# A mixture-of-experts router rebuilt: logits with tokens on partitions, combining weights turned in 32x32 blocks

## The chip, the cores and the metric

The kernel runs on one core of a Trainium2 chip. The metric is the device time of one launch, in microseconds (us). Five engines work side by side, each through its own queue in order: TensorE (PE in the rows; its weight loads are PEld), VectorE (DVE), ScalarE (ACT), GpSimd (POOL) and SyncE (SP), which here issues the DMAs. They wait for each other only through semaphores.

## The reference, cut to what matters

The program is four pairs of attention and feed-forward layers on 1024 tokens (B = 8 batches of P = 128 tokens) of width C = 256. The change lies in the feed-forward layer of the second pair, a mixture of E = 32 experts and a shared one:

```python
logits = x @ gate_weight.T                      # (1024, 32)
scores = softmax(logits, axis=-1)
group_scores = scores.reshape(T, 8, 4).max(axis=-1)
_, group_idx = top_k(group_scores, 3)           # 3 of 8 groups stay
tmp_scores = where(score_mask > 0, scores, 0.0)
topk_weight, topk_idx = top_k(tmp_scores, 6)    # 6 of 32 experts
topk_weight = topk_weight / (topk_weight.sum(-1, keepdims=True) + 1e-20)
combine = zeros((T, E)).at[arange(T)[:, None], topk_idx].add(topk_weight)
for w1, w2, w3, ce in experts:                  # all 32, dense
    h = silu(x @ w1.T) * (x @ w3.T)
    acc = acc + ce[:, None] * (h @ w2.T)
y = acc + silu(x @ sw1.T) * (x @ sw3.T) @ sw2.T # the shared expert
```

Every expert is applied to every token, and its hidden rows are scaled by that expert's column of the combining weights.

## The kernel before, in words

Everything is computed in 32-bit float. Where a product has to be accurate and fast, both operands are split in a high and a low part (LH and LL for the normalised tokens, WH and WL for expert weights, GWH and GWL for the router's), and three products of parts are summed. LH and LL lie with the width on partitions, as [128, 2, 1024].

**Logits (L2013 to L2027).** For each half g of 512 tokens, TensorE forms six products with a 128x32 part of the router's weights as the stationary operand and 512 tokens as the moving one. The result has the 32 experts on partitions. ScalarE copies it to the tile COMBT (L989), and TensorE turns it in eight small transposes (L2026), so that the 128 tokens of a batch lie on partitions and 8 x 32 logits along the row (bank 7 of ps). Four matmuls for another layer's thresholds (L2021, eight records in the trace) stand between.

**Router (VectorE, L1422 to L1486).** Some 45 small operations on [128, 8, 32] find the top three groups and top six experts and form the combining weights in the tile GT. Between them stand expert_up(0), (1), (2) and (3), the products of silu(gate) and up for the first tiles of work (L1493).

**Experts.** A unit of work t is one expert with one half of the tokens. Units 0 to 3 belong to the shared expert's two halves of hidden width and need no combining weight; unit 4 is the first that does. For each unit TensorE does gate_up(t) (L2038: 12 matmuls of 512 columns into two banks), ScalarE the silu (L971), VectorE the product HE (L1493), GpSimd the scaling by the combining weights CE (L732, from unit 4 on), ScalarE the high part HHE (L978), VectorE the low part HLE (L1499; GpSimd at L719 for units 0 to 3), and TensorE down(t) (L2047: 6 matmuls). TensorE's order is written out: gate_up runs ahead of down by two units (..., gate_up(4), down(2), gate_up(5), down(3), gate_up(6), down(4), ...). ScalarE takes silu(5) ahead of the high part of unit 4.

**Combining weights to where they are needed (L2063 to L2068, L998, L559 to L563).** Scaling needs expert e's 1024 weights in every partition. TensorE, behind gate_up(4), waits for GT (comb_ready) and for expert_up(3), transposes GT in eight blocks into banks 2 and 3 (L2066), and then waits (combT_ready) until ScalarE has copied them to COMBT [32, 1024] (L998), since these banks are the next gate_up's. SyncE stores COMBT to DRAM (comb, 32 rows of 4 KB), waits for its arrival, and loads row e into all 128 partitions of CE with one DMA per expert: 512 KB each, four ahead, then one whenever a slot of CE comes free (L571).

Semaphores carry all of this order; nothing is planned by a scheduler.

Of the kernel before, what the change touches and what calls it, by code (L numbers as in the profile page):

```python
# [16 lines left out]
P = 128  # L17
# [59 lines left out]
def build_program(nc, d, out_d):  # L77
    ctx = ExitStack()
    with ctx:
# [168 lines left out]
        ABOVE = rd.put("ABOVE", [P, C], F32)  # L248
        COMBT = rd.put("COMBT", [E, T], F32)
        rt = Region(lt_at)  # L250
# [198 lines left out]
        comb_ready = sem("comb_ready")  # L449
        lgT_psum = sem("lgT_psum")  # L450
        lgT_ready = sem("lgT_ready")
        combT_psum = sem("combT_psum")
        combT_ready = sem("combT_ready")
# [37 lines left out]
        def _(sp):  # L491
# [63 lines left out]
            for j in (4, 5):  # L555
                sp.wait_ge(w_lo, j - 4 + 1)
                load(RAWE[:, j % 4, :], d["moe"][j], raw_loaded[j % 4])

            sp.wait_ge(combT_ready, 1)  # L559
            sp.dma_start(d["comb"], COMBT[:]).then_inc(bounce_stored, 16)  # L560
            sp.wait_ge(bounce_stored, 32)
            for r_ in range(4):
                load(CE[:, r_, :], d["comb"][r_].partition_broadcast(P), ce_loaded[r_])  # L563

            def load_quad(i, slices):
                for q in range(QUAD):
                    sp.wait_ge(w_lo, i * QUAD + q + 3)
                    sp.dma_start(RAWE[:, (q + 2) % 4, :], d["moe"][bass.ds(i * QUAD + q + 6, 1)].rearrange("e p n -> (e p) n")
                                 ).then_inc(raw_loaded[(q + 2) % 4], 16)
                    sp.wait_ge(ce_done, i * 8 + 2 * q + 2)  # L570
                    sp.dma_start(CE[:, q, :], d["comb"][bass.ds(i * QUAD + q + 4, 1)].rearrange("e t -> (e t)").partition_broadcast(P)  # L571
                                 ).then_inc(ce_loaded[q], 16)
                if slices:
                    sp.wait_ge(w2_tern, i * 3 + 3)
                    sp.wait_ge(w2s_loaded, i * 16 + 32)
                    sp.dma_start(W2S[:, bass.ds(i % 2, 1)].rearrange("p a m n -> p (a m) n"),
                                 w2v[bass.ds(i + 2, 1)].rearrange("i p m n -> (i p) m n")).then_inc(w2s_loaded, 16)
# [16 lines left out]
        def _(pool):  # L594
# [129 lines left out]
            def pool_quad(i, last):  # L724

                for q in range(QUAD):
                    slot = q
                    for g in range(2):
                        pool.wait_ge(up_done, i * 8 + 4 + 2 * q + g + 1)
                        if g == 0:  # L730
                            pool.wait_ge(ce_loaded[slot], i * 16 + 16)
                        nc.gpsimd.tensor_tensor(HE[:, g], HE[:, g], CE[:, slot, g * NB:(g + 1) * NB], ALU.mult).then_inc(ce_done, 1)  # L732
                    if not (last and q >= 2):
                        pool.wait_ge(w_hi, i * QUAD + q + 5)
                        nc.gpsimd.tensor_tensor(WL[:, q], RAWE[:, q], WH[:, q].bitcast(F32), ALU.subtract).then_inc(w_lo, 1)  # L735
# [51 lines left out]
        def _(act):  # L787
# [198 lines left out]
            split_hi(3, SECOND_HALF)  # L986
            for g in range(2):
                act.wait_ge(lgT_psum, g + 1)
                nc.scalar.activation(COMBT[:, g * NB:(g + 1) * NB], ps[0:E, 4 + g, :], ACT.Copy).then_inc(lgT_ready, 1)  # L989
            act.wait_ge(rt_arg, 1)  # L990
# [5 lines left out]
            expert_hi(3, 1, up_done, 4)  # L996
            act.wait_ge(combT_psum, 1)
            nc.scalar.activation(COMBT[:], ps[0:E, 2:4, :].rearrange("p b n -> p (b n)"), ACT.Copy).then_inc(combT_ready, 1)  # L998

# [177 lines left out]
        def _(dve):  # L1177
# [332 lines left out]
            router_ties()  # L1510
            router_weights()
            expert_up(3, 1)
            dve.wait_ge(scales_loaded, 5 * 16)
# [260 lines left out]
        def _(pe):  # L1774
# [237 lines left out]
            transpose_ln(3)  # L2012
            for g in range(2):  # L2013
                pe.wait_ge(lnT_done, PAIRS * 3 + 2 * g + 2)
                for n, (x, w, k) in enumerate(passes):
                    last = nc.tensor.matmul(ps[0:E, 4 + g, :], w[:, k, :], x[:, k, g * NB:(g + 1) * NB],
                                            start=n == 0, stop=n == len(passes) - 1)
                last.then_inc(lgT_psum, 1)
            pe.wait_ge(w2_abs, W2_PIECES)
            for n in range(W2_PIECES // 3):  # L2020
                nc.tensor.matmul(ps[:, 7, B * E:B * E + 3], ONES[:], WSUM[:].rearrange("p (m n) -> p m n", m=3)[:, :, n],  # L2021
                                 start=n == 0, stop=n == W2_PIECES // 3 - 1)
            for b in range(B):
                if b % PAIRS == 0:
                    pe.wait_ge(lgT_ready, b // PAIRS + 1)
                last = nc.tensor.transpose(ps[:, 7, b * E:(b + 1) * E], COMBT[:, b * P:(b + 1) * P], IDENT[0:E, 0:E])  # L2026
            last.then_inc(logits_ready, 1)  # L2027

# [33 lines left out]

            pe.wait_ge(comb_ready, 1)  # L2063
            pe.wait_ge(up_done, 4)
            for b in range(B):
                last = nc.tensor.transpose(ps[0:E, 2 + b // 4, (b % 4) * P:(b % 4 + 1) * P], GT[:, b, :], IDENT[:])  # L2066
            last.then_inc(combT_psum, 1)
            pe.wait_ge(combT_ready, 1)  # L2068

# [279 lines left out]
```

## Time and profile before

| | us |
|---|---|
| median of 3 runs | 685.86 |
| lowest, highest | 684.93, 687.94 |
| the profiled execution | 687.01 |
| its span | 685.3 |
| mean granted clock of TensorE, of full speed | 0.988 |

| engine | busy us | share of the span |
|---|---|---|
| PE (TensorE matmul) | 614.1 | 90% |
| DVE (VectorE) | 499.5 | 73% |
| ACT (ScalarE) | 341.0 | 50% |
| POOL (GpSimd) | 294.8 | 43% |

Times inside the profile are counted from the start of the span. The stage of the experts runs from about 184 to 471 us, the router from 178 to 202. A view of stretches of time gives for each engine the busy time and, as PEclk, the clock that TensorE was granted (1.00 is 2.4 GHz, 0.50 is 1.2 GHz). Records of matmuls overlap, since they are pipelined: what one costs in a row of many is the distance between starts.

### The profile page before, as it was taken

The page shows a single profiled execution, that of the slowest core. Times are in us where ns is not written, and L with a number is a line of the kernel's source. Part 1 is how long each engine was busy: PE and PEld are TensorE (multiplying, and loading weights), DVE is VectorE, ACT ScalarE, POOL GpSimd, SP SyncE. Part 2 cuts the span into 40 slices and gives each one's busy share as a digit, 9 for nine tenths or more (in the row PEclk, how much of TensorE's full clock was granted, in tenths as well). Part 3 has the DMA queues.
Part 4 walks back from the last instruction along what each step waited for, and adds up shares of the span by engine and source line. Part 5 has one row for each costly group of instructions (what it writes and reads, how often), then busy time and mean ns, then how long its engine had stood idle before and what let it go on. Part 6 is the DMA issues. An engine that isn't in the chain of part 4 may idle for free.

```text
span 685.3 us, 10107 instructions
## 1 busy us (share of the span) xinstructions
PE 614.1 (90%) x3382; PEld 439.2 (64%) x3402; DVE 499.5 (73%) x882; ACT 341.0 (50%) x551; POOL 294.8 (43%) x261
## 2 busy tenths in 40 slices
PE   4998998998889999999999999997998776789776
PEld 3557765554568888888888888884455432567453
DVE  6998767998594666656565757566889798864796
ACT  3864354887532334333333333332676648634674
POOL 4001323333434666566565666653233356410254
PEclk9999999999998999999999999999999999999999
DMA  8810004400305333434333333200200000000001
GB/s 285 318 67 32 0 1 144 192 1 3 107 4 204 109 130 119 140 118 147 127 114 130 107 130 107 84 1 13 80 1 2 1 1 0 1 1 1 0 16 46
DMA packets 26936, 52.89 MB, mean 77 GB/s; under 512 B 3106, under 2 KB 15732, under 8 KB 26516
## 3 DMA queue, kind: packets, MB, share of 16 engines
q1 hardware_dynamic: 26900, 52.43, 22.4%
q8 instruction: 20, 0.33, 0.2%
q14 instruction: 16, 0.13, 0.1%
HBM read 49.66 MB, written 2.76 MB: 76 GB/s over the span
## 4 chain that ended last, share of the span: by engine, by line
PE 58%; DVE 17%; ACT 8%; issue 3%; POOL 2%; ACTq 0%; DVEq 0%; POOLq 0%
PE ps L2038 26%; PE ps L2047 13%; PE ps L1938 3%; ACT EX L945 3%; DVE EX L1380 2%; PE ps L1897 2%; DVE MX L1377 2%; ACT PT L941 2%; PE ps L1884 2%; PE ps L1779 2%; DVE T L1725 1%; PE ps L1959 1%; PE ps L1791 1%; PE ps L2149 1%; PE ps L2189 1%
## 5 line engine op out<-in xcount | busy, mean ns | idle before, releaser
L732 POOL TENSOR_TENSOR HE<-HE,CE 128x512 f32<-128x512 f32 x64 | 103.8, 1622 | 104.7 <-DVE HE L1493 98.5
L971 ACT ACTIVATE SGE<-ps 128x512 f32<-128x512 f32 x68 | 40.7, 598 | 161.1 <-PE ps L2038 161.1
L1493 DVE TENSOR_TENSOR HE<-SGE,ps 128x512 f32<-128x512 f32 x68 | 46.4, 682 | 85.9 <-ACT SGE L971 85.8
L2038 PE MATMUL ps<-LH,WH 128*128 128x512 f32 x272 | 84.7, 393 | 0.0
L2038 PE MATMUL ps<-LL,WH 128*128 128x512 f32 x272 | 84.2, 391 | 0.0
L2038 PE MATMUL ps<-LH,WL 128*128 128x512 f32 x272 | 84.1, 391 | 0.0
L1499 DVE TENSOR_TENSOR HLE<-HE,HHE 128x512 fp32r<-128x512 f32 x64 | 50.5, 789 | 14.8 <-ACT HHE L978 14.8
L2038 PEld LDWEIGHTS ps<-LH,WH 128*128 128x128 f32 x272 | 51.5, 190 | 10.8
L2038 PEld LDWEIGHTS ps<-LL,WH 128*128 128x128 f32 x272 | 51.5, 189 | 10.9
L2038 PEld LDWEIGHTS ps<-LH,WL 128*128 128x128 f32 x272 | 51.3, 189 | 10.7
L735 POOL TENSOR_TENSOR WL<-RAWE,WH 128x768 fp32r<-128x768 f32 x30 | 56.4, 1880 | 0.0
L2047 PE MATMUL ps<-HHE,WH 128*128 128x512 f32 x136 | 53.9, 396 | 2.8 <-DVE HLE L1499 1.5
L2047 PE MATMUL ps<-HHE,WL 128*128 128x512 f32 x136 | 53.4, 393 | 0.0
L2047 PE MATMUL ps<-HLE,WH 128*128 128x512 f32 x136 | 53.4, 393 | 0.0
L978 ACT ACTIVATE HHE<-HE 128x512 fp32r<-128x512 f32 x68 | 42.5, 625 | 20.2 <-POOL HE L732 15.9
L1526 DVE SCALAR_TENSOR_TENSOR WT<-W2S,NHT,ABOVE 128x256 f32 x24 | 42.8, 1782 | 3.5 <-DVE ABOVE L1524 0.2
L1377 DVE TENSOR_REDUCE MX<-ps 128x8 f32<-128x1024 f32 x32 | 39.0, 1219 | 7.3 <-PE ps L1959 7.0
L1938 PE MATMUL ps<-IDENT,EX 128*128 128x128 f32 x256 | 34.9, 279 | 8.7 <-ACT EX L945 8.6
L941 ACT ACTIVATE PT<-ps 128x1024 f32<-128x1024 f32 x32 | 32.8, 1023 | 18.8 <-PE ps L1938 18.7
L1380 DVE TENSOR_TENSOR EX<-ps,MX 128x1024 f32<-128x1024 f32 x32 | 39.2, 1224 | 1.1
L1938 PEld LDWEIGHTS ps<-IDENT,EX 128*128 128x128 f32 x256 | 27.5, 140 | 17.5 <-ACT EX L945 17.3
L1959 PE MATMUL ps<-KM,LT 64*128 64x512 f32 x128 | 36.1, 641 | 0.4 <-issue 0.4
(331 smaller groups left out, 1272.6 us busy)
## 6 DMA issues: line engine op xcount, KB each, us to landing
CE<-comb SPq DMA_DIRECT2D x32, 512.0 KB, 4.0
RAWE<-in_moe SPq DMA_DIRECT2D x34, 384.0 KB, 4.4
W2F<-in_w SPq DMA_DIRECT2D x1, 3072.0 KB, 13.6
W2S<-in_w SPq DMA_DIRECT2D x8, 384.0 KB, 4.7
RAWGU<-in_wgu SPq DMA_DIRECT2D x1, 1408.0 KB, 6.4
X<-in_x SPq DMA_DIRECT2D x2, 512.0 KB, 3.9
CTXT<-in_ctxT SPq DMA_DIRECT2D x1, 1024.0 KB, 5.1
CTX<-in_ctx SPq DMA_DIRECT2D x1, 1024.0 KB, 8.5
```

The source lines that it names most:

```text
L732: nc.gpsimd.tensor_tensor(HE[:, g], HE[:, g], CE[:, slot, g * NB:(g + 1) * NB], ALU.mult).then_inc(ce_done, 1)
L735: nc.gpsimd.tensor_tensor(WL[:, q], RAWE[:, q], WH[:, q].bitcast(F32), ALU.subtract).then_inc(w_lo, 1)
L941: nc.scalar.activation(PT[:, (s - 1) % 2].rearrange("p h q -> p (h q)"), ps[:, 4:6, :].rearrange("p b n -> p (b n)"), ACT.Copy).then_inc(a ...
L1377: link(nc.vector.tensor_reduce(MX[:, s % 2], sc, AX.X, ALU.max))
L1380: nc.vector.tensor_tensor(EX[:, s % 2], sc, MX[:, s % 2].rearrange("p (h a) -> p h a", a=1).broadcast_to([P, HK, P]), ALU.subtract).then_i ...
L1493: nc.vector.tensor_tensor(HE[:, q], SGE[:, q], ps[:, 2 * q + 1, :], ALU.mult).then_inc(up_done, 1)
L1499: nc.vector.tensor_tensor(HLE[:, q], HE[:, q], HHE[:, q].bitcast(F32), ALU.subtract).then_inc(lo_done, 1)
L1526: nc.vector.scalar_tensor_tensor(WT2[:, m, bass.ds(i * C, C)], w, NHT[:, m:m + 1], ABOVE[:], ALU.is_lt, ALU.subtract).then_inc(w2_tern, 1)
L1938: last = nc.tensor.transpose(ps[:, bank + h // 4, (h % 4) * P:(h % 4 + 1) * P], EX[:, s % 2, h, :], IDENT[:])
L1959: last = nc.tensor.matmul(out, queries[rows, k, b * P:(b + 1) * P], KM[rows, s % 2].rearrange("p h t -> p (h t)"), start=not masked, stop= ...
L2038: last = nc.tensor.matmul(ps[:, 2 * q + m, :], w[:, slot, (2 * m + k) * P:(2 * m + k + 1) * P], x[:, k, g * NB:(g + 1) * NB], start=n == 0 ...
L2047: last = nc.tensor.matmul(ps[:, 4 + 2 * c + g, :], w[:, slot, 2 * C + c * P:2 * C + (c + 1) * P], h[:, g, :], start=first and n == 0, stop ...
```

## The change

The roles of the two operands in the logits are swapped: for each of the eight batches the 128x128 tile of tokens is the stationary operand and the 32 columns of the router's weights are the moving one, six products each, 48 in all. The logits come out with tokens on partitions, straight into bank 7. The copies to COMBT, the tile itself and the eight transposes go. The threshold matmuls now stand between the two halves of the logits.

The combining weights are turned by VectorE: one instruction transposes every 32x32 block of GT [128, 256] in place of the block, into EQ, so that partition 32i+e holds expert e's weights for tokens 32i to 32i+31 of each batch. It stands between the router's last operation and expert_up(3). TensorE's transposes of GT, its three waits around them and ScalarE's copy go. SyncE stores EQ as 128 rows of 1 KB, and the load of one expert collects four runs of 1 KB for each partition instead of one of 4 KB. CE then has its tokens in the order (i, b, t), so GpSimd's scaling at L732 reads CE in runs of 32 elements, and addresses HE in the same manner.

```diff
             sp.wait_ge(combT_ready, 1)
-            sp.dma_start(d["comb"], COMBT[:]).then_inc(bounce_stored, 16)
+            sp.dma_start(d["comb"], EQ[:].rearrange("p b e -> p (b e)")).then_inc(bounce_stored, 16)
             sp.wait_ge(bounce_stored, 32)
             for r_ in range(4):
-                load(CE[:, r_, :], d["comb"][r_].partition_broadcast(P), ce_loaded[r_])
+                load(CE[:, r_, :].rearrange("p (i f) -> p i f", i=P // E), by_expert[r_].partition_broadcast(P), ce_loaded[r_])
...
-                        nc.gpsimd.tensor_tensor(HE[:, g], HE[:, g], CE[:, slot, g * NB:(g + 1) * NB], ALU.mult).then_inc(ce_done, 1)
+                        rows = HE[:, g].rearrange("p (b i t) -> p b i t", b=PAIRS, t=E)
+                        share = CE[:, slot, :].rearrange("p (i b t) -> p b i t", b=B, t=E)[:, g * PAIRS:(g + 1) * PAIRS]
+                        nc.gpsimd.tensor_tensor(rows, rows, share, ALU.mult).then_inc(ce_done, 1)
...
-            for g in range(2):
-                act.wait_ge(lgT_psum, g + 1)
-                nc.scalar.activation(COMBT[:, g * NB:(g + 1) * NB], ps[0:E, 4 + g, :], ACT.Copy).then_inc(lgT_ready, 1)
...
-            act.wait_ge(combT_psum, 1)
-            nc.scalar.activation(COMBT[:], ps[0:E, 2:4, :].rearrange("p b n -> p (b n)"), ACT.Copy).then_inc(combT_ready, 1)
...
             router_weights()
+            dve.wait_ge(comb_ready, 1)
+            nc.vector.transpose(EQ[:].rearrange("p b e -> p (b e)"), GT[:].rearrange("p b e -> p (b e)")).then_inc(combT_ready, 1)
             expert_up(3, 1)
...
-            for g in range(2):
-                pe.wait_ge(lnT_done, PAIRS * 3 + 2 * g + 2)
-                for n, (x, w, k) in enumerate(passes):
-                    last = nc.tensor.matmul(ps[0:E, 4 + g, :], w[:, k, :], x[:, k, g * NB:(g + 1) * NB],
-                                            start=n == 0, stop=n == len(passes) - 1)
-                last.then_inc(lgT_psum, 1)
+            def logits(h):
+
+                pe.wait_ge(lnT_done, PAIRS * 3 + 2 * h + 2)
+                for b in range(h * PAIRS, (h + 1) * PAIRS):
+                    for n, (x, w, k) in enumerate(passes):
+                        last = nc.tensor.matmul(ps[:, 7, b * E:(b + 1) * E], x[:, k, b * P:(b + 1) * P], w[:, k, :],
+                                                start=n == 0, stop=n == len(passes) - 1)
+                return last
+
+            logits(0)
             pe.wait_ge(w2_abs, W2_PIECES)
...
-            for b in range(B):
-                if b % PAIRS == 0:
-                    pe.wait_ge(lgT_ready, b // PAIRS + 1)
-                last = nc.tensor.transpose(ps[:, 7, b * E:(b + 1) * E], COMBT[:, b * P:(b + 1) * P], IDENT[0:E, 0:E])
-            last.then_inc(logits_ready, 1)
+            logits(1).then_inc(logits_ready, 1)
...
-            pe.wait_ge(comb_ready, 1)
-            pe.wait_ge(up_done, 4)
-            for b in range(B):
-                last = nc.tensor.transpose(ps[0:E, 2 + b // 4, (b % 4) * P:(b % 4 + 1) * P], GT[:, b, :], IDENT[:])
-            last.then_inc(combT_psum, 1)
-            pe.wait_ge(combT_ready, 1)
```

On TensorE, at the logits (ps is the accumulator memory, operands are given as moving, stationary), before:

```order
L1791 MATMUL ps<-IDENT,LN 128x128 x16
L2016 MATMUL ps<-LH,GWH 32x512 x2
L2016 MATMUL ps<-LL,GWH 32x512 x2
L2016 MATMUL ps<-LH,GWL 32x512 x2
L2016 MATMUL ps<-LH,GWH 32x512 x2
L2016 MATMUL ps<-LL,GWH 32x512 x2
L2016 MATMUL ps<-LH,GWL 32x512 x2
L2021 MATMUL ps<-WSUM,ONES 128x3 x4
L2026 MATMUL ps<-IDENT,COMBT 128x32 x8
L2038 MATMUL ps<-LH,WH 128x512 x2
```

and now, from the end of the first half's last batch to the first gate_up (the three rows of one batch stand four times ahead of the thresholds and four times behind them; one batch of either half is shown):

```order
L2016 MATMUL ps<-GWH,LH 128x32 x2
L2016 MATMUL ps<-GWH,LL 128x32 x2
L2016 MATMUL ps<-GWL,LH 128x32 x2
L2023 MATMUL ps<-WSUM,ONES 128x3 x4
L2016 MATMUL ps<-GWH,LH 128x32 x2
L2016 MATMUL ps<-GWH,LL 128x32 x2
L2016 MATMUL ps<-GWL,LH 128x32 x2
```

Twelve products of 512 columns and eight transposes became 48 products of 32 columns, with nothing between them and gate_up(0).

On VectorE, at the end of the router (GT holds the combining weights, HE is expert_up(3)), before:

```order
L1484 TENSOR_SCALAR RM<-RM 128x8
L1485 RECIPROCAL RM<-RM 128x8
L1486 TENSOR_TENSOR GT<-SC,RM 128x256
L1493 TENSOR_TENSOR HE<-SGE,ps 128x512
L1514 RECIPROCAL SQR<-SQR 128x256
```

and now:

```order
L1480 RECIPROCAL RM<-RM 128x8
L1481 TENSOR_TENSOR GT<-SC,RM 128x256
L1508 STREAM_TRANSPOSE EQ<-GT 128x256
L1488 TENSOR_TENSOR HE<-SGE,ps 128x512
L1511 RECIPROCAL SQR<-SQR 128x256
```

The block transpose moved in front of expert_up(3), on which gate_up(5) waits.

## Rows read from the trace of the kernel before

**Rows 1.** The page: span and TensorE's share.

```profile
span 685.3 us, 10107 instructions
PE 614.1 (90%) x3382; PEld 439.2 (64%) x3402; DVE 499.5 (73%) x882; ACT 341.0 (50%) x551; POOL 294.8 (43%) x261
```

**Rows 2.** Stretches: busy us of engines (instructions), PEclk, DMA share, GB/s.

```profile
217.00:249.64 32.64, 32.64 (x146) 27.03 (x145) 20.39 (x23) 11.98 (x21) 20.30 (x13) 1.00 0.38 125
217.00:463.00 246.00, 246.00 (x1087) 203.71 (x1086) 154.56 (x169) 89.41 (x150) 151.72 (x91) 1.00 0.33 112
200.90:204.10 3.20, 1.07 (x9) 0.70 (x8) 3.10 (x6) 1.16 (x2) 1.01 (x1) 1.00 0.00 0
204.80:207.80 3.00, 2.98 (x7) 2.41 (x8) 0.69 (x1) 0.99 (x2) 0.00 (x0) 0.50 0.26 68
207.80:210.80 3.00, 3.00 (x8) 2.32 (x8) 0.00 (x0) 0.00 (x0) 0.28 (x1) 0.50 0.91 320
211.50:215.00 3.50, 3.50 (x17) 2.88 (x16) 2.12 (x3) 1.12 (x2) 1.67 (x2) 1.00 0.86 336
```

**Rows 3.** Order of time, the logits: start us, us, engine, line, tiles, [idle before].

```profile
178.81 0.65 PE L2016 MATMUL ps<-LH,GWH 128*32 128x512 f32 x2 [0.65 <-DVE LL L1233]
181.25 0.65 PE L2016 MATMUL ps<-LH,GWH 128*32 128x512 f32 x2 [0.86 <-DVE LL L1233]
182.68 0.95 PE L2021 MATMUL ps<-WSUM,ONES 128*128 128x3 f32 x8
184.16 0.73 PE L2038 MATMUL ps<-LH,WH 128*128 128x512 f32 x2
184.34 0.42 DVE L1425 TENSOR_REDUCE RM<-ps 128x8 f32<-128x256 f32 x1 [3.14 <-PE ps L2026]
187.92 0.69 DVE L1493 TENSOR_TENSOR HE<-SGE,ps 128x512 f32<-128x512 f32 x1 [0.41 <-ACT SGE L971]
```

**Rows 4.** The same view, end of the router to down(4).

```profile
200.32 0.61 PE L2038 MATMUL ps<-LH,WL 128*128 128x512 f32 x2
201.33 0.42 DVE L1486 TENSOR_TENSOR GT<-SC,RM 128x256 f32<-128x256 f32 x1
202.50 1.03 PE L2066 MATMUL ps<-IDENT,GT 128*32 128x128 f32 x8 [1.56 <-DVE HE L1493]
203.57 1.01 ACT L998 ACTIVATE COMBT<-ps 32x1024 f32<-32x1024 f32 x1 [0.55 <-PE ps L2066]
204.81 0.79 PE L2047 MATMUL ps<-HHE,WH 128*128 128x512 f32 x1 [1.28 <-ACT COMBT L998]
206.56 1.75 SPq L493 DMA_DIRECT2D CE<-comb  x4
210.53 1.28 POOL L732 TENSOR_TENSOR HE<-HE,CE 128x512 f32<-128x512 f32 x1 [6.17 <-DMA CE<-comb]
215.99 0.39 PE L2047 MATMUL ps<-HHE,WH 128*128 128x512 f32 x1
```

**Rows 5.** PE and PEld in stretches: ten transposes at full, five at half clock.

```profile
177.10:178.10 1.00, 1.00 (x10) 0.82 (x8) 0.00 (x0) 0.00 (x0) 1.00 0.07 26
175.70:176.70 1.00, 0.96 (x5) 0.96 (x5) 0.41 (x2) 0.00 (x0) 0.50 0.86 258
```

**Rows 6.** PE in order of time: 256 columns on full weights; 17-column weights; a gap.

```profile
78.10 0.28 PE L1897 MATMUL ps<-W0D,HL 128*128 128x256 f32 x1
78.22 0.28 PE L1897 MATMUL ps<-W0D,HH 128*128 128x256 f32 x1
...
117.22 1.09 PE L1938 MATMUL ps<-IDENT,EX 128*128 128x128 f32 x8 [1.61 <-ACT EX L945]
...
119.73 0.63 PE L1982 MATMUL ps<-PT,V 128*17 128x128 f32 x16
```

**Rows 7.** Stretches elsewhere, columns as in rows 2.

```profile
117.20:121.00 3.80, 3.77 (x36) 2.30 (x37) 2.08 (x2) 2.35 (x3) 1.04 (x1) 1.00 1.02 425
50.50:53.90 3.40, 1.85 (x10) 1.01 (x10) 3.40 (x13) 0.00 (x0) 0.00 (x0) 1.00 0.00 0
54.00:57.30 3.30, 2.97 (x9) 2.43 (x9) 3.30 (x14) 0.00 (x0) 1.58 (x4) 0.50 0.00 0
586.40:589.80 3.40, 1.64 (x6) 0.42 (x6) 2.87 (x8) 2.45 (x6) 1.56 (x2) 1.00 0.00 0
589.80:593.20 3.40, 2.74 (x18) 1.82 (x18) 2.92 (x6) 3.24 (x4) 1.62 (x2) 1.00 0.00 0
```

**Rows 8.** Groups of instructions: VectorE, GpSimd products; busy us, mean ns, idle before.

```profile
L1499 DVE TENSOR_TENSOR HLE<-HE,HHE 128x512 fp32r<-128x512 f32 x64 | 50.5, 789 | 14.8 <-ACT HHE L978 14.8
L978 ACT ACTIVATE HHE<-HE 128x512 fp32r<-128x512 f32 x68 | 42.5, 625 | 20.2 <-POOL HE L732 15.9
L1514 DVE RECIPROCAL SQR<-SQR 128x256 f32<-128x256 f32 x1 | 1.7, 1746 | 0.0
L732 POOL TENSOR_TENSOR HE<-HE,CE 128x512 f32<-128x512 f32 x64 | 103.8, 1622 | 104.7 <-DVE HE L1493 98.5 <-DMA CE<-comb 6.2
L735 POOL TENSOR_TENSOR WL<-RAWE,WH 128x768 fp32r<-128x768 f32 x30 | 56.4, 1880 | 0.0
L682 POOL TENSOR_TENSOR KM<-CTXT,HALFM 128x512 f32<-128x512 f32 x16 | 17.0, 1064 | 31.6 <-PE ps L1959 29.4 <-DVE LN L1217 1.5 <-DVE X L1364 0.7
```

**Rows 9.** DMA issues: tile, count, KB each, us to landing.

```profile
CE<-comb SPq DMA_DIRECT2D x32, 512.0 KB, 4.0
RAWE<-in_moe SPq DMA_DIRECT2D x34, 384.0 KB, 4.4
W2S<-in_w SPq DMA_DIRECT2D x8, 384.0 KB, 4.7
```

More of the change, by code:

```diff
@@ L248, in build_program @@
         ABOVE = rd.put("ABOVE", [P, C], F32)
-        COMBT = rd.put("COMBT", [E, T], F32)
         rt = Region(lt_at)
@@ L449, in build_program @@
         comb_ready = sem("comb_ready")
-        lgT_psum = sem("lgT_psum")
-        lgT_ready = sem("lgT_ready")
-        combT_psum = sem("combT_psum")
         combT_ready = sem("combT_ready")
@@ L557, in _ @@
                 load(RAWE[:, j % 4, :], d["moe"][j], raw_loaded[j % 4])
+            by_expert = d["comb"].rearrange("(i e) f -> e i f", e=E)
             sp.wait_ge(combT_ready, 1)
-            sp.dma_start(d["comb"], COMBT[:]).then_inc(bounce_stored, 16)
+            sp.dma_start(d["comb"], EQ[:].rearrange("p b e -> p (b e)")).then_inc(bounce_stored, 16)
             sp.wait_ge(bounce_stored, 32)
             for r_ in range(4):
-                load(CE[:, r_, :], d["comb"][r_].partition_broadcast(P), ce_loaded[r_])
+                load(CE[:, r_, :].rearrange("p (i f) -> p i f", i=P // E), by_expert[r_].partition_broadcast(P), ce_loaded[r_])
             def load_quad(i, slices):
@@ L570, in load_quad @@
                     sp.wait_ge(ce_done, i * 8 + 2 * q + 2)
-                    sp.dma_start(CE[:, q, :], d["comb"][bass.ds(i * QUAD + q + 4, 1)].rearrange("e t -> (e t)").partition_broadcast(P)
+                    sp.dma_start(CE[:, q, :].rearrange("p (i f) -> p i f", i=P // E),
+                                 by_expert[bass.ds(i * QUAD + q + 4, 1)].rearrange("e i f -> (e i) f").partition_broadcast(P)
                                  ).then_inc(ce_loaded[q], 16)
@@ L2341 @@
     drams["scales"] = nc.dram_tensor("scales", [SCALE_COLS, P], F32, kind="Internal").ap()
-    drams["comb"] = nc.dram_tensor("comb", [E, T], F32, kind="Internal").ap()
+    drams["comb"] = nc.dram_tensor("comb", [P, B * E], F32, kind="Internal").ap()
     drams["keys3"] = nc.dram_tensor("keys3", [KC, P, T], F32, kind="Internal").ap()
```

## The prediction, made before the changed kernel was run

> **What bounds the kernel now.** I read the page first: TensorE is busy for 90% of a span of 685.3 us [rows 1], so what counts is where TensorE stands still or runs slowly. The second view was the stretches of time. In the stage of the experts TensorE is busy for all of 246 us at full clock [rows 2]: 0.227 us from one 512-column matmul to the next there, 18 of them for each unit. Nothing in the change shortens that work, so the result depends on one thing: when TensorE gets into this dense run. Third, the order of time around the router [rows 3, 4]. TensorE's last matmuls of gate_up(4) start at 200.3; then it waits for expert_up(3), does the eight transposes from 202.5, waits for ScalarE's copy, and goes on with down(2) at 204.81. The clock falls in that pause: the two stretches behind it run at 0.50 with some 7 matmuls in 3 us, 0.43 us each, and full clock is back ahead of 211.5 [rows 2]. The point by which I measure is the start of down(4), 215.99 [rows 4], since from there on everything is dense and moves as one piece. What ends its predecessors' waits is the router on VectorE; behind it comes a second chain (store of the weights, load of CE, GpSimd, ScalarE, VectorE) that is hidden before: GpSimd gets CE at 210.53, and TensorE comes to down(4) only at 215.99.
>
> **Removed: the pause and the slow stretch.** gate_up(4) ends at about 200.9, down(2) begins at 204.81: 3.9 us. From there to about 210.9, 6.1 us at 0.43 in place of 0.227 us a matmul cost another 2.9 us. So 6.8 us are on offer. They go as far as the other two chains let TensorE run ahead. Two copies of ScalarE at the logits and one at the end go too; ScalarE has idle time there and only the last was waited for.
>
> **Added: small products on TensorE.** The stationary operand is now a full 128x128 tile for each product. The nearest rows are transposes, which also load 128 columns of weights each time: 8 loads and 10 starts in 1.0 us at full clock, 5 at half clock [rows 5], and products with 256 columns moving, 0.12 us apart [rows 6]. I take 0.11 us at full and 0.21 us at half clock. The lower bound is 0.024 us, from 16 products with only 17 weight columns in 0.63 us [rows 6]; the upper is 0.125. So one half of the logits costs 24 x 0.11 = 2.64 us. The first half starts at 178.81, when the tokens' low part is there, as before; the second could start at 181.25 [rows 3], but the first half and the eight threshold records (0.10 us apart, 0.86 us) stand in front. At full clock: 178.81 + 2.64 + 0.86 + 2.64 = 184.95. Before, gate_up(0) began at 184.16. So even without any trouble the router and gate_up(0) start 0.8 us later: the wait for ScalarE's copies that goes was short and lay behind the thresholds.
>
> **The clock in this stretch** is the step on which most depends. What did TensorE do before it fell elsewhere? It fell at 53.9 after a stretch in which it executed ten 128-column transposes, although it was busy for 1.85 of 3.4 us; it kept full speed after a stretch with six 512-column matmuls and only 1.64 us busy [rows 7]; and it fell after the eight transposes of 202.5 [rows 2]. So short products did not keep it up. Now nothing wider than 32 columns runs from the end of the transposes until gate_up(0), over 6 us, against twelve 512-column products before. I expect a fall at about the end of the first half, 181.45. Then: thresholds 8 x 0.21 = 1.7, second half 24 x 0.21 = 5.04, gate_up(0) starts at 188.2 (before 184.16). How long the low clock lasts once matmuls are dense: 6.1 us after 204.81, less elsewhere (dense from 54.9, back by 57.4). I take all of gate_up(0) at low clock and the rest at full: 12 x 0.43 = 5.16 in place of 2.72. expert_up(0), at 187.92 before, follows the end of gate_up(0) and so comes 4.0 + 2.4 = 6.45 us later. The router's own first operations need 3.2 us from the logits and stay hidden behind that. The Trainium skill, "TensorE: Matmul & The Clock Gate", Part 4, says that work in transpose mode does not count as busy for the clock in the way that other matmuls do; the products here are no transposes. If it were only the mode, not the width, that mattered in rows 7, the clock would stay up and the sum would be that of the first rival.
>
> **From the router to down(4).** VectorE's operations between expert_up(0) and the combining weights keep their order and lengths: GT starts at 201.33 + 6.45 = 207.78 and ends 0.42 later [rows 4], at 208.2. The block transpose is in no row. From below I bound it at 0.2, from above at 1.75 us, the slowest VectorE operation on 256 columns [rows 8]; I take 0.42, what GT's own operation on the same tile takes, and 0.05 for the handoff: 208.67. According to the Trainium skill, "Vector Engine (DVE) Microarchitecture Reference", section 3.8, the transposing array sustains one element per cycle and lane; that points to the lower half of these bounds, and no run here shows it yet. Store and arrival: before, the copy ends at 204.58 and the CE loads are issued at 206.56, 1.98 us; the 128 KB are the same and I keep it: 210.65. From issue to GpSimd's start 3.97 us before [rows 4]. Runs of 1 KB cost little in the trace: W2S, 384 KB in 1 KB runs, lands in 4.7 us, RAWE, as many bytes in 3 KB runs, in 4.4 [rows 9]. I add 0.3 (bounds 0 and 1.6, if all four loads of the first batch have to be paid by the first): 214.92. Then GpSimd 1.28, the high part 0.63, the low part 0.79 and handoffs 0.1 [rows 4, 8]: down(4) at 217.72.
>
> Is TensorE there? gate_up(0) ends at 193.4; 60 matmuls to the end of gate_up(4), 13.6: 207.0; down(2) 1.4: 208.4; gate_up(5) waits for expert_up(3), 208.67 + 0.05 + 0.69 = 209.4; with down(3) and gate_up(6) 6.8 more: 216.2. So it waits 1.5 us for the chain of the weights, which is now the one that ends last. A gap of 1.6 us in dense work left the clock at 1.00 [rows 6, 7], so I charge no second fall; if it came it would cost up to 2.9 us.
>
> **The sum.** 217.72 - 215.99 = +1.73 us. The profiled execution's own time is 687.01, 1.7 above its span and 1.15 above the median of 685.86. So 687.0 + 1.7 = **688.7 us**. I deduct nothing for the 1.15: part of it may be the length of the slow stretch at 205 to 211, and that stretch is gone either way.
>
> **At nothing** I put: GpSimd's changed pattern (it is idle for 98.5 us waiting for HE [rows 8]), the four times as many packets (DMA share 0.33 in the stage [rows 2]), ScalarE's dropped copies and the earlier SyncE. The loads of CE are issued four experts ahead, each expert takes 36 x 0.227 = 8.2 us.
>
> **Rivals.** First, *the clock stays up*: the small products count for as much as wide ones. For it: TensorE has no gap between them, unlike in the stretches where the clock fell. Against it: rows 7. Then gate_up(0) starts 0.8 later, GT ends at 202.55, is turned at 203.0, CE is loaded from 205.0 and in use at 209.3, and down(4) starts at 212.1, 3.9 us earlier than before: 683.1, faster than before. It decides from the point at which the fall would cost less than 5.6 us in all.
>
> Second, *GpSimd becomes the bound*: the scaling in runs of 32 elements. An expert costs GpSimd 2 x 1.62 + 1.88 = 5.1 us [rows 8] of 8.2. The point from which it decides is a product of (8.2 - 1.88) / 2 = 3.15 us. At twice the cost, 3.24, the loop takes 8.36 us an expert, 30 x 0.17 = 5 us more, and the first and the last unit wait some 1.6 us each for it: 697 with the low clock, 691 with the high. Against it: the product at L682, whose second operand is a per-head mask repeated over the tokens, takes 1.06 us for as many elements, less than the plain one.
>
> Third, *the weights' chain is longer*: the transpose at 1.75 and the CE loads at +1.6 instead of +0.3 add 2.6 us to either clock: 691.3 or 685.7.
>
> **Chances.** Low clock in the logits, as forecast: 0.50, with its own range 686.5 to 691.0 (a fall two us sooner or up to gate_up(0)'s start, products at 0.10 to 0.125). Clock stays up: 0.33, 682 to 684.5. GpSimd the bound: 0.08. A longer chain: 0.09, spread between. What a measurement can tell from no change is 0.5%, 3.4 us: 682.4 to 689.3. The forecast itself lies inside, its upper part (0.2 of the 0.5) outside; with the second rival and part of the third that makes 0.30 slower. Of the first rival 0.15 lies below 682.4. The rest, 0.55, is no change. The range of 8 in 10 has to hold both clocks: 682.0 to 691.5.
>
> **What would show it.** Right: PEclk 0.50 in a stretch that begins between 180 and 185 and ends in gate_up(0) or (1); the new products about 0.11 and then 0.21 us apart; no TensorE wait near 203 but a wait of 1 to 2 us before down(4), ended by the low part of unit 4; GpSimd's wait for CE the cause. Wrong: PEclk 1.00 throughout 178 to 190 (then 683), products much denser than 0.1 us, L732 over 3 us, or down(4) not waiting at all.

## The result: slower by 1.1%, outside the range

| | before | after |
|---|---|---|
| median, us | 685.52 (6 runs) | 692.86 (6 runs) |
| lowest, highest | 684.01, 687.94 | 692.45, 695.31 |
| the profiled execution | 687.01 | 694.05 |
| its span | 685.3 | 692.2 |
| mean granted clock | 0.988 | 0.976 |

The ratio is 1.0113 (95% interval 1.0096 to 1.0129). The forecast was 688.7, the range 682.0 to 691.5. The profiled executions differ by 7.04 us.

**The page of the kernel after**: first its head (busy us and share of the span), then groups (busy, mean ns, idle before), then DMA issues (KB each, us to landing).

```profile
span 692.2 us, 10164 instructions
PE 622.4 (90%) x3422; PEld 446.0 (64%) x3422; DVE 499.4 (72%) x883; ACT 339.2 (49%) x548; POOL 294.5 (43%) x261
...
L732 POOL TENSOR_TENSOR HE<-HE,CE 128x512 f32<-128x512 f32 x64 | 103.6, 1619 | 105.8 <-DVE HE L1488 99.0
L735 POOL TENSOR_TENSOR WL<-RAWE,WH 128x768 fp32r<-128x768 f32 x30 | 56.8, 1895 | 0.0
...
CE<-comb SPq DMA_DIRECT2D x32, 512.0 KB, 8.3
RAWE<-in_moe SPq DMA_DIRECT2D x34, 384.0 KB, 8.7
W2S<-in_w SPq DMA_DIRECT2D x8, 384.0 KB, 8.9
```

Against [rows 8], GpSimd's scaling in runs of 32 elements takes 1619 ns, before 1622: nothing. Against [rows 9], the load of one expert's weights lands after 8.3 us instead of 4.0. RAWE and W2S, which the change doesn't touch, land after 8.7 and 8.9 instead of 4.4 and 4.7.

**The logits, in order of time** (start us, us, engine, line, tiles, [idle before]), to be held against [rows 3]:

```profile
178.22 0.39 PE L2016 MATMUL ps<-GWH,LH 128*128 128x32 f32 x2 [0.70 <-DVE LL L1228]
178.46 0.37 PE L2016 MATMUL ps<-GWH,LL 128*128 128x32 f32 x2
...
180.92 1.24 PE L2023 MATMUL ps<-WSUM,ONES 128*128 128x3 f32 x8
182.01 0.59 PE L2016 MATMUL ps<-GWH,LH 128*128 128x32 f32 x2
182.44 0.59 PE L2016 MATMUL ps<-GWH,LL 128*128 128x32 f32 x2
...
187.13 1.20 PE L2036 MATMUL ps<-LH,WH 128*128 128x512 f32 x2
187.40 0.42 DVE L1420 TENSOR_REDUCE RM<-ps 128x8 f32<-128x256 f32 x1 [6.80 <-PE ps L2016]
...
193.04 0.69 DVE L1488 TENSOR_TENSOR HE<-SGE,ps 128x512 f32<-128x512 f32 x1 [2.47 <-ACT SGE L971]
```

In the first half two small products take 0.24 and 0.22 us, in the second 0.43: full clock, then half clock. gate_up(0) begins at 187.13 instead of 184.16, expert_up(0) at 193.04 instead of 187.92.

**From the router to down(4)**, the same view, the answer to [rows 4]:

```profile
206.47 0.42 DVE L1481 TENSOR_TENSOR GT<-SC,RM 128x256 f32<-128x256 f32 x1
206.93 0.45 DVE L1508 STREAM_TRANSPOSE EQ<-GT 128x256 f32<-128x256 f32 x1
207.40 0.34 SPq L557 DMA_DIRECT2D comb<-EQ  x1
209.11 4.32 SPq L489 DMA_DIRECT2D CE<-comb  x4
216.80 2.48 POOL L732 TENSOR_TENSOR HE<-HE,CE 128x512 f32<-128x512 f32 x2 [6.81 <-DMA CE<-comb]
219.89 0.80 PE L2045 MATMUL ps<-HHE,WH 128*128 128x512 f32 x1 [4.77 <-DVE HLE L1494]
```

From the issue of the first CE load to GpSimd's start 7.69 us pass, before 3.97. The four loads occupy SyncE for 4.32 us, before 1.75. TensorE stands still for 4.77 us and starts down(4) at 219.89, 3.90 later than before.

**Stretches of the same trace** (TensorE, its loads, VectorE, ScalarE, GpSimd; PEclk, DMA share, GB/s), the answer to [rows 2]:

```profile
217.00:463.00 246.00, 243.11 (x1060) 201.04 (x1061) 153.19 (x165) 88.66 (x148) 153.85 (x91) 0.99 0.59 120
178.00:181.40 3.40, 3.18 (x29) 3.19 (x29) 1.45 (x3) 1.77 (x4) 3.40 (x3) 1.00 0.36 116
181.60:191.40 9.80, 9.80 (x38) 8.93 (x38) 2.90 (x10) 1.70 (x2) 2.19 (x2) 0.50 0.23 80
219.90:225.90 6.00, 6.00 (x14) 4.74 (x15) 3.45 (x4) 0.78 (x2) 3.27 (x2) 0.50 0.64 189
```

The clock is at 1.2 GHz from about 181.6 to past gate_up(0)'s fourth pair, and again for 6 us behind the pause. There 14 matmuls run where 6.0/0.227 = 26.4 did before: 12.4 x 0.227 = 2.8 us lost. With down(4)'s 3.9 that is 6.7 of the 7.04 us. In the dense run, 27 matmuls fewer fit into the same 246 us than before, 6.1 us. The end of the pause (2.9 us from 217.0) and the low stretch are 5.7 of these, so the slower loads cost the rest of the run 0.4 us at most. The DMA share went from 0.33 to 0.59 at about the same GB/s: the DMA engines spend longer on the same bytes.

### The profile page after: what moved, and what is told of

Its sections match the earlier page's. It is cut to its first block, busy times and chain, and to the rows that moved or that the text cites. A ratio compares the mean times of both kernels' runs of the same rounds, so it can differ in the third digit from the quotient of the medians.

```text
span 692.2 us, 10164 instructions
## 1 busy us (share of the span) xinstructions
PE 622.4 (90%) x3422; PEld 446.0 (64%) x3422; DVE 499.4 (72%) x883; ACT 339.2 (49%) x548; POOL 294.5 (43%) x261
## 4 chain that ended last, share of the span: by engine, by line
PE 50%; DVE 13%; ACT 6%; issue 3%; POOL 2%; DVEq 0%; ACTq 0%; POOLq 0%
PE ps L2036 25%; PE ps L2045 12%; PE ps L1935 2%; ACT EX L945 2%; DVE T L1722 1%; ACT PT L941 1%; PE ps L2141 1%; PE ps L1776 1%; PE ps L2016 1%; PE ps L2181 1%; PE ps L2193 1%; PE ps L2230 1%; DVE SQW L1644 1%; POOL X L630 1%; PE ps L1788 1%
## 5 line engine op out<-in xcount | busy, mean ns | idle before, releaser
L732 POOL TENSOR_TENSOR HE<-HE,CE 128x512 f32<-128x512 f32 x64 | 103.6, 1619 | 105.8 <-DVE HE L1488 99.0
L1523 DVE SCALAR_TENSOR_TENSOR WT<-W2S,NHT,ABOVE 128x256 f32 x24 | 41.4, 1727 | 3.5 <-DVE ABOVE L1521 0.2
```

The costliest lines, as they stand in the source:

```text
L732: nc.gpsimd.tensor_tensor(rows, rows, share, ALU.mult).then_inc(ce_done, 1)
L1523: nc.vector.scalar_tensor_tensor(WT2[:, m, bass.ds(i * C, C)], w, NHT[:, m:m + 1], ABOVE[:], ALU.is_lt, ALU.subtract).then_inc(w2_tern, 1)
```

## The experiments

"Landing" is the time from a load's issue until its data are there; a "low stretch" is one in which TensorE's clock is at 1.2 GHz. Theory: three costs add up. The small products let the clock fall (some 3 us, and the router late by 5). The CE loads land 3.7 us late because of how their pieces lie in DRAM. The long pause that this leaves lets the clock fall once more. The rival for the second: it is the 1 KB size of the runs. The median of the kernel before is 685.0 to 685.5 in all comparisons.

**4 KB runs.** SyncE spreads the store instead, so that one expert's four pieces lie side by side, and each load reads one run of 4 KB. The later loads are changed in the same way.

```diff
-            sp.dma_start(d["comb"], EQ[:].rearrange("p b e -> p (b e)")).then_inc(bounce_stored, 16)
+            sp.dma_start(d["comb"].rearrange("e (i f) -> i e f", i=P // E), EQ[:].rearrange("p b e -> p (b e)")).then_inc(bounce_stored, 16)
...
-                load(CE[:, r_, :].rearrange("p (i f) -> p i f", i=P // E), by_expert[r_].partition_broadcast(P), ce_loaded[r_])
+                load(CE[:, r_, :], d["comb"][r_].partition_broadcast(P), ce_loaded[r_])
```

> The changed kernel with one thing undone: the store spreads the turned weights so that an expert's four runs lie side by side in DRAM, and each load of CE has runs of 4 KB again. Theory (the first load of CE took 7.7 us from issue to use instead of 4.0, and the pause it caused let the clock fall a second time): landing back to about 4.0 us, down(4) at about 216 instead of 219.9, no low clock behind it, 3.9 + 2.9 us less, 686 us. Rival (GpSimd's or the store's new pattern holds it up, not the length of the runs): landing stays near 8 us, 692 to 693 us.

Measured: 691.31 us, ratio 1.0097 (1.0070 to 1.0124). In order of time:

```profile
204.74 0.43 DVE L1479 TENSOR_TENSOR GT<-SC,RM 128x256 f32<-128x256 f32 x1
205.68 0.69 SPq L556 DMA_DIRECT2D comb<-EQ  x1
209.16 1.76 SPq L489 DMA_DIRECT2D CE<-comb  x4
213.10 2.49 POOL L730 TENSOR_TENSOR HE<-HE,CE 128x512 f32<-128x512 f32 x2 [4.84 <-DMA CE<-comb]
216.19 0.52 PE L2043 MATMUL ps<-HHE,WH 128*128 128x512 f32 x1 [2.81 <-DVE HLE L1492]
```

The 686 expected was missed. The first load is in use after 3.94 us again, 3.75 us less than in the kernel after. Yet the store now takes 3.48 us to the first load's issue, against 1.71: 1.77 us, about half the gain, are paid there, and the clock still falls behind the 2.81 us pause. So the new layout as a whole is worth 2.0 us in the traces and 1.6 in the medians (691.31 against 692.86, whose intervals overlap). That down(4) starts 3.7 us earlier here than in the kernel after is more than this: in this execution the low stretch at the logits was shorter, and GT came 1.7 us sooner, which the edit doesn't touch.

**The new logits alone**, in the kernel before:

```diff
-                    last = nc.tensor.matmul(ps[0:E, 4 + g, :], w[:, k, :], x[:, k, g * NB:(g + 1) * NB],
+                        last = nc.tensor.matmul(ps[:, 7, b * E:(b + 1) * E], x[:, k, b * P:(b + 1) * P], w[:, k, :],
...
-                last = nc.tensor.transpose(ps[:, 7, b * E:(b + 1) * E], COMBT[:, b * P:(b + 1) * P], IDENT[0:E, 0:E])
+            logits(1).then_inc(logits_ready, 1)
```

> The kernel before with only the logits changed (48 small products), the combining weights as before. Theory (small products let the clock fall, gate_up(0) and the router come 5.1 us later, and nothing behind them absorbs it): clock 0.50 from about 181 to 192, pause of TensorE before down(2) as before, 690 to 691 us. Rival (the fall came from the second half's position or from something in the weights' path): clock stays up, 686 us.

Measured: 690.21 us, 1.0083 (1.0055 to 1.0111). The fall is there without the rest of the change:

```profile
183.00:189.80 6.80, 6.80 (x26) 6.12 (x26) 2.77 (x10) 1.70 (x2) 0.28 (x1) 0.50 0.13 50
```

and then, around the wait for the old transposes and the copy:

```profile
204.00:212.00 8.00, 5.07 (x26) 3.74 (x25) 5.03 (x9) 2.85 (x4) 1.26 (x1) 1.00 0.13 36
```

The time is as expected: the logits alone make the kernel slower by 4.8 us, well over half of the loss. One thing was not expected. gate_up(0) starts 2.3 us and expert_up(0) 3.9 us later than before, but down(4), at 217.65, only 1.7 later. The pause before down(2) is there as before, but in this execution no low clock follows it, where the kernel before lost 2.9 us [rows 2]. The two profiled executions differ by 2.2 us and the medians by 4.8; the one of the kernel before lies 1.5 us above its median, this one 1.0 below.

**The turn by VectorE alone**, with the old logits, once with 1 KB runs as in the change and once with the spread store and 4 KB runs (the diff of the first experiment):

> The kernel before with only the weights' path changed (turned by VectorE, stored as 128 rows, loaded in runs of 1 KB), logits as before. Theory: turned at 202.2, CE loads issued at 203.9, in use 7.7 us later at 211.6, down(4) at 214.6 after a pause of nearly 5 us, then a stretch at low clock (2.9 us): 1.4 us earlier and 2.9 later than before, 687 us. Rival (the slow landing was caused by the shifted stage, not by the runs): landing 4 us, down(4) at 211, 681 us.

> The kernel before with the weights turned by VectorE, but loads of CE in runs of 4 KB and the logits as before. Theory: CE in use at 207.9, down(4) at 210.7 with a wait of about 1 us and no fall of the clock, 5.3 us earlier than before: 680 to 682 us. Rival (something else behind down(4) takes the gain back, as a second low stretch): 684 to 686 us.

Measured: 688.76, 1.0049 (1.0033 to 1.0066), and 685.74, 1.0004 (0.9992 to 1.0015). In the first, the wait and down(4) came as expected and the time 1.8 us above the 687; in the second the gain expected (680 to 682) was missed and the rival came. down(4) of the first and of the second:

```profile
214.64 0.79 PE L2051 MATMUL ps<-HHE,WH 128*128 128x512 f32 x1 [5.14 <-DVE HLE L1500]
```

```profile
212.20 0.80 PE L2049 MATMUL ps<-HHE,WH 128*128 128x512 f32 x1 [2.87 <-DVE HLE L1498]
```

The second starts down(4) 3.8 us earlier than before, and loses part of it again to a low stretch behind the 2.87 us pause (212.2 to 215.6 at 0.50). With 1 KB runs down(4) is 2.4 later than that and the low stretch twice as long. From down(4) to the end of the span the second needs 471.4 us, the kernel before 469.3. So the turn brings down(4) forward by 3.8 us, the clock behind the pause takes 2.1 of it again, and the median shows no gain. With 1 KB runs 32 KB apart it is a loss of 3.3 us. The logits alone (4.8) and the turn with these runs (3.3) add up to 8.1 us, the whole change measured 7.3: the two costs are nearly independent.

**The distance of the runs.** Two kernels keep 1 KB runs and change how they lie, in a DRAM tensor with rows of 1.25 KB. One puts an expert's four rows side by side, 1.25 KB apart, and spreads the store for it; the other keeps the order and the store of the kernel after, so that they lie 40 KB apart instead of 32. The diff of the first:

```diff
-            by_expert = d["comb"].rearrange("(i e) f -> e i f", e=E)
+            by_expert = d["comb"].rearrange("(e i) w -> e i w", e=E)[:, :, 0:B * E]
...
-            sp.dma_start(d["comb"], EQ[:].rearrange("p b e -> p (b e)")).then_inc(bounce_stored, 16)
+            sp.dma_start(d["comb"].rearrange("(e i) w -> i e w", e=E)[:, :, 0:B * E], EQ[:].rearrange("p b e -> p (b e)")).then_inc(bounce_stored, 16)
...
-    drams["comb"] = nc.dram_tensor("comb", [P, B * E], F32, kind="Internal").ap()
+    drams["comb"] = nc.dram_tensor("comb", [P, B * E + 64], F32, kind="Internal").ap()
```

> The changed kernel, still with runs of 1 KB per partition, but the four runs of an expert lie 1.25 KB apart in DRAM instead of 32 KB. Theory A (it is the 512 packets of 1 KB that take long): landing of CE stays at 8.3 us, 693 us. Theory B (it is the distance of 32 KB, reads that fall on the same part of memory): landing near 4 us, 690 us.

> The changed kernel with rows of 1.25 KB in DRAM, so that an expert's four runs of 1 KB lie 40 KB apart instead of 32 KB. Theory A (packets of 1 KB): landing stays at 8.3 us, 693 us. Theory B (a distance that is a power of two): landing near 4 us, 690 us.

Measured: 690.32, 1.0087 (1.0054 to 1.0119), and 692.58, 1.0108 (1.0083 to 1.0133). Packets and DMA issues of the one with close runs:

```profile
DMA packets 39309, 52.90 MB, mean 77 GB/s; under 512 B 3094, under 2 KB 32232, under 8 KB 38888
CE<-comb SPq DMA_DIRECT2D x32, 512.0 KB, 4.0
RAWE<-in_moe SPq DMA_DIRECT2D x34, 384.0 KB, 4.4
```

and with runs 40 KB apart:

```profile
DMA packets 39321, 52.90 MB, mean 77 GB/s; under 512 B 3106, under 2 KB 32244, under 8 KB 38900
CE<-comb SPq DMA_DIRECT2D x32, 512.0 KB, 8.1
RAWE<-in_moe SPq DMA_DIRECT2D x34, 384.0 KB, 8.4
```

This settles the size: as many packets of 1 KB land in 4.0 us when they are neighbours. For these loads it is the distance of the four runs that doubles the time. The Trainium skill, "DMA: Bandwidth & Descriptors", "Latency and other measured facts", reports slow transfers for row pitches of 512 KiB to 8 MiB at powers of two, and full rate again after padding by 4 KiB. This case agrees that distance matters, but the measurement differs in the rest: 32 KB is slow already (8.3 us), and 40 KB, which is no power of two, is as slow (8.1 us), so here padding doesn't help.

Distance alone is not enough, though. The tensor that W2S is loaded from is [3, 128, 2048] in DRAM: each partition collects three runs of 1 KB that lie 1 MB apart, with 8 KB from one partition to the next, and such a load lands after 4.7 us [rows 9]. There every partition reads runs of its own; in a load of CE all 128 partitions read the same four. Whether it is the two together that are slow, and why, no run shows.

**One wide product per batch in the logits**, on the kernel with 4 KB runs, and then three. A wide product is a matmul of 512 columns in bf16 whose result nobody reads. The diff of the three:

```diff
+                    for _ in range(3):
+                        nc.tensor.matmul(ps[:, 4, :], IDENTB[:], CAUSAL[:].rearrange("p a t -> p (a t)"), start=True, stop=True)
```

> The first experiment (4 KB runs) with one more instruction behind each batch of the logits: a matmul with 512 columns into an unused bank, whose result nobody reads, eight in all, 1.8 us of work. Theory (TensorE's clock falls there because for 6 us it executes nothing but 32-column products): PEclk 1.00 through 178 to 190, the small products 0.11 us apart throughout, gate_up(0) starts about 1 us sooner than in the first experiment in spite of 1.8 us more work, expert_up(0) about 3 us sooner, 688 us. Rival (small products are slow and the clock low for another reason): clock falls as before, 693 us.

> As the run with one 512-column bf16 product per batch between the small products of the logits (4 KB runs), but with three per batch: it asks whether it is the narrowness of the small products that lets the clock fall at all, since one per batch had not kept it. Theory (the width is what counts): no product of the logits is spaced 0.21 apart, gate_up(0) runs its twelve matmuls 0.22 apart, and the added products cost up to 8 x 3 x 0.22 = 5.2 us less what the low clock had cost there (about 5.2), so the time stays near 691. Rival (any long run of products with few columns between wide ones lets it fall): the low stretch of 6.8 us is there again, and the time comes out at about 694 to 696.

Measured with one: 691.13, 1.0090 (1.0067 to 1.0113), and the clock fell all the same, at 184.0: a miss. Measured with three: 691.61, 1.0094 (1.0062 to 1.0127), and now it stays up throughout:

```profile
178.00:226.00 48.00, 44.56 (x225) 35.80 (x226) 29.75 (x69) 13.32 (x22) 19.84 (x14) 1.00 0.29 99
...
187.61 0.48 PE L2014 MATMUL ps<-GWH,LH 128*128 128x32 f32 x2
187.94 0.37 PE L2014 MATMUL ps<-GWH,LL 128*128 128x32 f32 x2
188.16 0.37 PE L2014 MATMUL ps<-GWL,LH 128*128 128x32 f32 x2
188.39 0.82 PE L2017 MATMUL ps<-CAUSAL,IDENTB 128*128 128x512 bf16 x3
188.86 0.82 PE L2036 MATMUL ps<-LH,WH 128*128 128x512 f32 x2
```

So a stretch of nothing but small products lets the clock fall although TensorE has no gap in it, and enough wide ones among them hold it. The kernel before says the same: twelve products of 512 columns in its place, with gaps of 0.65 and 0.86 us [rows 3], and no fall. To hold the clock costs about what it gives: with the added products a batch takes 1.25 us instead of 0.67, 8 x 0.58 = 4.6 us in all, and 691.61 is what the kernel without them had (691.31).

**The pause filled.** The kernel after, with 19 wide products ahead of down(4); the loop's first round is written out for it. keep_busy waits for the semaphore that it names and then issues the products (16, then 3):

```diff
+                        if type(i) is int and i == 0 and q == 1 and g == 0:
+                            keep_busy(2, up_done, 6, 16)
+                            keep_busy(2, ce_done, 1, 3)
```

> The kernel after, with sixteen 512-column bf16 products into bank 2 in the pause ahead of down(4) behind the sixth completion of expert_up, and three more behind the first scaled expert; nothing else. It prices the second low stretch of the kernel after, which had the matmuls 0.43 us apart from 219.9 to about 226 us and is put down at 2.9 us. Theory (the pause itself costs 3.9 us by the late landing and the low clock behind it another 2.9): down(4) still starts at about 219.9, its matmuls come 0.22 apart, and the time falls by about 2.9 us, to some 690 us against 692.9. Rival (the low clock behind down(4) is hidden by other waits there, all of the 7 us being the landing): the clock stays up as well, and the time stays within 0.7 us of 692.9. The CE loads land in about 8 us by both.

Measured: 690.86, 1.0073 (1.0050 to 1.0097), 2.0 less than the kernel after, where 2.9 was expected.

```profile
213.93 4.28 PE L1776 MATMUL ps<-CAUSAL,IDENTB 128*128 128x512 bf16 x19
218.70 0.50 PE L2045 MATMUL ps<-HHE,WH 128*128 128x512 f32 x1 [0.49 <-DVE HLE L1494]
219.03 0.39 PE L2045 MATMUL ps<-HLE,WH 128*128 128x512 f32 x1
219.26 0.40 PE L2045 MATMUL ps<-HHE,WL 128*128 128x512 f32 x1
```

Its landing is still slow (8.4 us), but behind the filled pause the matmuls start 0.23 us apart. From down(4)'s start to the span's end this execution needs 470.4 us, the kernel after 472.3. So the second fall costs about 2 us of the loss, somewhat under the 2.8 that its stretch shows. The other traces agree: this length is 469.3 to 470.4 us in the seven kernels without a fall right behind down(4)'s start, and 470.9 to 472.5 in the six with one.

**A version without the losses.** Old logits, the turn, four plain stores of 32 partitions instead of the spread one, 4 KB runs; once so, and once with ten wide products in the pause. The diff is against the version with the spread store:

```diff
-            sp.dma_start(d["comb"].rearrange("e (i f) -> i e f", i=P // E), EQ[:].rearrange("p b e -> p (b e)")).then_inc(bounce_stored, 16)
-            sp.wait_ge(bounce_stored, 32)
+            for i in range(P // E):
+                sp.dma_start(d["comb"][:, i * B * E:(i + 1) * B * E], EQ[i * E:(i + 1) * E].rearrange("p b e -> p (b e)")).then_inc(bounce_stored, 16)
+            sp.wait_ge(bounce_stored, 16 + 64)
```

> The old logits, the block transpose, four stores of 32 partitions each instead of one spread over all experts' rows, and 4 KB runs; without the ten 512-column products ahead of down(4) that the version at 683.8 us has. It parts the gain of that version. Theory: the four stores bring CE's issue to about 204.1 (205.05 with the spread store) and so give 0.9 us; the pause ahead of down(4) of about 2 us still has the clock fall there for 3.4 us, which costs about 1.7: so 684.8 to 685.5. Rival (the stores give the whole gain, and the products ahead of down(4) nothing): 683.8 within 0.5 us.

> A version meant to be the fastest: logits as before, weights turned by VectorE, stored by four DMAs of 32 rows each side by side for each expert, CE loaded in runs of 4 KB, and, only ahead of the first down(4), ten 512-column matmuls into bank 2 (free there) in TensorE's pause, results unread. Theory (in the kernel with old logits and 4 KB runs the store took 3.45 us, the pause before down(4) 2.9 us and let the clock fall for 3.4 us): CE loads issued about 0.6 us sooner, down(4) at about 211.5, no low clock behind it: 682 to 683.5 us. Rival (time behind down(4) is lost elsewhere): 685 us.

Measured: 685.11, 0.9996 (0.9981 to 1.0010), without the products, 683.77, 0.9980 (0.9966 to 0.9995), with them. The latter, in order of time:

```profile
201.19 1.74 SPq L560 DMA_DIRECT2D comb<-EQ  x4
204.09 1.79 SPq L492 DMA_DIRECT2D CE<-comb  x4
207.99 2.51 POOL L734 TENSOR_TENSOR HE<-HE,CE 128x512 f32<-128x512 f32 x2 [4.21 <-DMA CE<-comb]
209.00 2.11 PE L1781 MATMUL ps<-CAUSAL,IDENTB 128*128 128x512 bf16 x9
211.10 0.50 PE L2050 MATMUL ps<-HHE,WH 128*128 128x512 f32 x1
```

Four stores bring the loads' issue 2.90 us behind the first store, against 3.45 with the spread one. The version with the products is faster than before by 0.2%, a small gain that excludes zero, and just above the 682 to 683.5 expected. The one without them fell into its expected range (684.8 to 685.5), but not by the expected way: in its trace no fall follows the 2.57 us pause. What the ten products give is therefore not shown, as the two intervals overlap.

down(4) starts 3.4 us earlier than in the kernel before without the products, and 4.9 us earlier with them. The profiled executions differ by nearly as much (684.09 and 682.22 against 687.01), the medians only by 0.4 and 1.2 within their own comparisons. The kernel before was profiled in an execution 1.5 us above its median, these two in executions 1.0 and 1.6 below theirs. In the second, the first product of the logits also started 1.0 us sooner (177.78 instead of 178.81). Where the other executions differ wasn't traced.

## Why the prediction was wrong, step by step

- **The clock in the logits: the mechanism right, the delay sized too large.** Products 0.11 and then 0.21 us apart, a fall near 181.5, gate_up(0) at 187.13 (forecast 188.2). All 24 products of the second half ran at half clock, and most of gate_up(0). expert_up(0) came 5.1 us later (forecast 6.45); the products began 0.6 us earlier in this execution, and full clock returned before gate_up(0)'s end. The rival that the clock stays up fell. By the Trainium skill, "TensorE: Matmul & The Clock Gate", Part 4, work in transpose mode does not count as busy in the way that other matmuls do. That rule alone doesn't explain this fall, as the 32-column products are no transposes.
- **The block transpose: right.** 0.45 us against 0.42 taken and 0.2 to 1.75 as bounds. The Trainium skill, "Vector Engine (DVE) Microarchitecture Reference", section 3.8, has the transposing array sustain one element per cycle and lane. The trace agrees as far as it goes: 0.45 us for 256 elements a lane, about as long as the plain operation on the same tile (0.42).
- **Store to issue:** 1.71 us, forecast 1.98. With the earlier router, the loads were issued at 209.11 instead of 210.65.
- **The step that failed: "I add 0.3 (bounds 0 and 1.6)" for the CE loads.** It measured 7.69 - 3.97 = 3.7 us, over twice the upper bound. The row it rested on, W2S with its 1 KB runs [rows 9], has the same run length and even larger distances, but each of its partitions reads other bytes. A load of CE gives the same four runs, 32 KB apart, to all 128 partitions, and for such a load the distance doubles the time. No row of before had that pattern. The bound from above shared the flaw; it only spread issue time over the four loads.
- **Its consequence, "I charge no second fall".** That was worked out for a wait of 1.5 us. The wait was 4.77, and the clock fell behind it, at 2.8 us by the stretch; "if it came it would cost up to 2.9 us" was the right price. With it: 1.73 of forecast, 2.17 for down(4) at 219.89 instead of 217.72, and 2.8, together 6.7 of 7.04 us.
- **Luck:** down(4) was missed by only 2.17 us because the loads were issued 1.54 us sooner than forecast. The wait behind them was missed by 7.69 - 4.27 = 3.4 us, and the rest of the chain by 0.3.
- **At nothing:** GpSimd's pattern, ScalarE and SyncE's earlier store cost nothing that the traces show, and the rival of GpSimd fell. "The four times as many packets" came with a cost: not by their number (the close runs have the same) but by how they lie, above. The loads four experts ahead hid it in the loop, which is why 8.3 us a load cost only the first one.
- **The range** put the longer chain at 0.09 and no case with low clock and late landing above 691.5. The two costs have separate causes, as the runs with each alone show, and should have been added there.

## What to carry to other kernels

A load's price is read from a row with the same pattern, not only the same run length: ask also how far apart its pieces lie and whether all partitions read the same ones. Where the layout can be chosen, put what one broadcast load collects side by side, and count what the store pays for it. Swapping operands so that the narrow one moves can leave TensorE busy and yet slow: count what wide work is left in the stretch, and add the half-speed time of what follows. When a wait is moved behind a long chain, work out the chance of a fall of the clock at both ends of the chain's own range, not for its central value alone. Where two executions are compared, ask first how far each lies from its kernel's median.

## What the runs showed of the hardware

- Loads broadcast to 128 partitions from four 1 KB runs: 4.0 us at 1.25 KB distance, 8.3 at 32 KB, 8.1 at 40 KB. They also slow the other loads of the core: RAWE 4.4 to 8.7 us. A load in which each partition reads its own three runs of 1 KB, 1 MB apart (W2S), took 4.7.
- Storing a tile of 128 partitions with 1 KB each as one DMA in an order that isn't the partitions' takes 3.4 to 3.5 us to the next issue (five kernels), in order 1.7 (four kernels); as four DMAs in order 2.9 (two).
- Pauses of TensorE ahead of down(4) and the clock behind them: 0.40 and 2.57 us, no fall; 2.81, 2.86 and 2.87, a fall in three kernels; 2.82 and 2.87, none in two others; 4.69, 4.77 and 5.14, a longer one in all three. The same length goes both ways, so a forecast there can only be a chance.
- Products of 32 columns with a new 128x128 stationary tile each start 0.11 us apart at full clock and 0.21 at half. In a row of them without a gap the clock fell in all of the seven kernels with the new logits that have none or one wide product of 512 columns to six of them, and in the one with three it did not.
